# Adapter weights streamed in 2 MB tiles of four rows a partition, with the base weights added by TensorE

## Chip, core and metric

The kernel runs on one core of one Trainium2 chip. The metric is device time of one execution in microseconds; the runs before gave 383.08 to 383.27. The core has TensorE (PE, matrix products and transposes), VectorE (DVE) and ScalarE (ACT) for elementwise work, GpSimd (POOL), SyncE (SP), whose queue issues most transfers, and 16 DMA engines between HBM and the on-chip memory SBUF of 128 partitions. TensorE writes to the accumulation memory PSUM, in banks of 512 f32 columns.

## What is computed

A linear layer whose weights are a base plus a weighted sum of 32 quantized adapters, with a residual:

```python
# x (32, 64, 1024) f32; wq (32, 1024, 1024) int32; weight (1024, 1024) f32; bq (32, 1024) int32
dW = jnp.einsum('i,ijk->jk', scale * wscale, wq.astype(f32)) + jnp.dot(scale, wzp.astype(f32))
W = weight + dW
db = jnp.einsum('i,ij->j', scale * bscale, bq.astype(f32)) + jnp.dot(scale, bzp.astype(f32))
b = bias + db
x = x + jnp.einsum('bsi,oi->bso', x, W) + b
```

`wzp` and `bzp` are the same vector of 32 numbers (`_lenS`, here `zp`). The adapters `wq` are 134.2 MB, x and the output 8.4 MB each, the base weights 4.2 MB.

## The kernel before

The 1024 rows of W are taken in 16 units of 64 rows (`H`). In a unit, partition p = 4c + a holds rows 2c and 2c + 1 (`c` up to 31) of one group `a` of four groups of eight adapters. The step i of a unit loads adapters i, i + 8, i + 16 and i + 24 at once: one tile of 1 MB, 8 KB in each partition, from rows 32 MiB apart between neighbouring groups. Eight such tiles make a unit, 128 the kernel, and a ring of five places takes them.

SP issues four loads of x (2 MB each, 16 KB a partition) and then the tiles in order; tile t waits until tile t - 5 is summed. After the sixth tile of a unit it issues the load of the next unit's base weights into `stage`, in which every fourth partition (a = 0) holds two rows and the others zeros. ACT's queue issues, before its computing starts, the coefficients, the first `stage` load, and what the bias needs: three small columns, `bq` (32 rows of 4 KB) and the bias row.

VectorE sums: W = tile x coefficient + W (L244), one instruction a tile; the first of a unit adds to `stage` in place of W. W has two places, used in turn. POOL adds 1 to the diagonal of the staged weights (L199), which brings the residual into the product.

TensorE first transposes x (L267, ScalarE copies to `xT`) and computes the bias column (L275). Then a unit runs through `add_w` (L289): four matmuls with `fold` add the four groups of partitions and leave 128 partitions of 512 columns in PSUM; ScalarE copies this to `folded` with the zero-point term (L422); `turn_w` (L298) transposes it; ScalarE copies it to `WT` (L428). 32 matmuls with `xT` (L350) make the unit's 64 outputs for all 2048 tokens. ScalarE adds the bias (L433), TensorE turns the result back (L305), and ScalarE writes it into `y` over x (L438). TensorE takes its work in the written order: products of unit u, `add_w(u + 1)`, the first turning back, `turn_w(u + 1)`, the second.

The last unit is divided finer: `keep_warm` (L314) runs two matmuls whose result is not used after the last tile but one is summed; `add_last` (L323) folds in two halves, and ScalarE (L451, L454) and VectorE (L250, L252) each take one. Products (L382), turning back (L369) and VectorE's copies (L256) go by quarters, and each quarter is stored. All but the last 128 output columns are stored by one transfer that is issued behind the last tile.

Of the kernel before, what the change touches and what calls it, by code (L numbers as in the profile page):

```python
# [11 lines left out]
P = 128  # L12
H = P // 2
F = 4
G = P // F
BANK = 512
RING = 5
# [3 lines left out]
def cond_linear_residual(nc: bass.Bass, x, scale, wq, wscale, bq, bscale, zp, weight, bias, out):  # L21
# [7 lines left out]
    SLOT = 2 * IN  # L29
# [3 lines left out]
    assert Q == 4 and N % F == 0 and TT % X_TILE == 0 and NF > RING and H == 2 * G  # L33
# [8 lines left out]
    with ctx:  # L42
# [11 lines left out]
        WT = sb("WT", [P, 2, KT, H])  # L54
# [4 lines left out]
        fold = sb("fold", [P, G])  # L59
# [20 lines left out]
        stage_loaded = sem("stage_loaded")  # L80
# [3 lines left out]
        stage_zeroed = sem("stage_zeroed")  # L84
# [26 lines left out]

        b_rows = W[0:N + 1, 1, 0:OUT]
        bq_rows = W[0:N, 1, OUT:2 * OUT].bitcast(I32)

# [30 lines left out]
        def last_w_turned(s):  # L145
            return turn[:, 2 + (UNITS - 1 + s) % 2, 0:BANK // 2].rearrange("k (j r c) -> k j r c", r=2, c=G)

        def last_WT(s):
            return WT[:, (UNITS - 1) % 2, s * KT // 2:(s + 1) * KT // 2, :].rearrange("k j (c r) -> k j r c", r=2)

        def paired_rows(rows):
            return rows.rearrange("(c r) k -> c (r k)", r=2)

        @block.sync
        def _(sp):
# [26 lines left out]
        def _(pool):  # L182
            nc.gpsimd.memset(stage[:, :], 0.0).then_inc(stage_zeroed, 1)
            nc.gpsimd.memset(ident[:, :], 0.0).then_inc(zeroed, 1)
            nc.gpsimd.memset(pick[:, :, :], 0.0).then_inc(zeroed, 1)
            pool.wait_ge(zeroed, 2)
# [6 lines left out]
            pool.wait_ge(picked, F)  # L193
# [296 lines left out]
```

## Time and profile before

| | us |
|---|---|
| median of three runs | 383.11 (383.08 to 383.27) |
| the profiled execution, its own time | 382.98 |
| its span, first to last instruction | 380.8 |
| VectorE busy | 306.4 (80%) |
| TensorE busy | 306.2 (80%) |
| ScalarE busy | 74.8 (20%) |
| loads' queue (q1), of 16 DMA engines | 98.6% of the span |
| mean granted TensorE clock | 0.928 |

Busy times are sums over the span, and a kernel of several stages may have a different limit in each. The share of a DMA queue is the time its packets took, summed over the 16 engines, as a share of 16 spans; a little over 100% can stand there, since packets overlap. The chain that ended last is followed back from the last instruction, at each step to what released it. The granted clock of 1.00 is 2.4 GHz, 0.50 is 1.2 GHz.

### The profile page before, as it was taken

The numbers are of one execution on the slowest core, as the hardware profiler recorded it, in microseconds if no ns is written. First come the engines' busy times: TensorE is split into PE (matmuls) and PEld (weight loads), VectorE is DVE, ScalarE is ACT, GpSimd is POOL, SyncE is SP. The second block draws the span as 40 slices with busy tenths as digits, with TensorE's granted clock in tenths as the row PEclk, the third lists the DMA queues.
The fourth block names the chain that finished last, engine by engine and source line by source line (L and its number), as shares of the span: only waits on it lengthen the run. The fifth ranks groups of instructions, "written<-read, shape, count | busy, mean of one in ns | idle before, by whom it ended". The sixth has DMA issues, their size and how long they took to land.

```text
span 380.8 us, 3916 instructions
## 1 busy us (share of the span) xinstructions
PE 306.2 (80%) x1612; PEld 126.1 (33%) x1612; DVE 306.4 (80%) x146; ACT 74.8 (20%) x114; POOL 33.1 (9%) x44
## 2 busy tenths in 40 slices
PE   0981349997979798897979797969789696969996
PEld 0870313333324242333333232314232232323363
DVE  0018998998999898989899998989898989989701
ACT  1682010301212121203030211202121203021210
POOL 3000002010020202020202001020202020100000
PEclk9997557998989989898989899999999999999999
DMA  7999999999999999999999999999999999999994
GB/s 253 432 383 422 423 420 422 422 420 420 422 420 421 422 421 422 422 419 424 419 420 421 421 422 421 421 422 419 422 419 422 423 419 422 421 422 422 417 409 134
DMA packets 24595, 155.63 MB, mean 409 GB/s; under 512 B 3041, under 2 KB 5089, under 8 KB 7170
## 3 DMA queue, kind: packets, MB, share of 16 engines
q1 hardware_dynamic: 23904, 154.94, 98.6%
q10 hardware_dynamic: 674, 0.45, 0.4%
q8 instruction: 13, 0.21, 0.2%
q14 instruction: 4, 0.03, 0.0%
HBM read 146.99 MB, written 8.39 MB: 408 GB/s over the span
## 4 chain that ended last, share of the span: by engine, by line
DMA 69%; DVE 23%; PE 5%; issue 1%; SPq 1%; DVEq 0%; ACT 0%; ACTq 0%
DMA ring<-_itok_Bx4096x_dram 69%; DVE W L244 23%; PE acc L382 4%; SPq L163 1%; SPq L157 1%; PE acc L369 0%; PE turn L323 0%; PE acc L305 0%; ACT yT L461 0%; PE turn L334 0%; DVE y L256 0%; DVEq L241 0%; DVEq L243 0%; DVE zp_colf L223 0%; DVE b_coef L222 0%
## 5 line engine op out<-in xcount | busy, mean ns | idle before, releaser
L244 DVE SCALAR_TENSOR_TENSOR W<-ring,coef_f,W 128x2048 f32<-128x2048 int32 x112 | 263.4, 2352 | 23.8 <-DMA ring<-_itok_Bx4096x_dram 13.3
L350 PE MATMUL acc<-xT,WT 128*64 128x512 f32 x960 | 212.0, 600 | 4.6 <-ACT WT L428 4.6
L350 PEld LDWEIGHTS acc<-xT,WT 128*64 128x64 f32 x960 | 68.8, 138 | 138.4 <-issue 131.2
L433 ACT ACTIVATE yT<-acc,b_col 128x512 f32<-128x512 f32 x30 | 20.6, 687 | 189.8 <-PE acc L350 189.8
L199 POOL TENSOR_TENSOR stage<-stage,pick 128x32 f32<-128x32 f32 x32 | 29.9, 954 | 299.8 <-DMA stage<-in_L_cond_weight_dram 299.8
L289 PE MATMUL turn<-W,fold 128*32 128x512 f32 x120 | 23.4, 862 | 40.5 <-DVE W L244 40.5
L244 DVE SCALAR_TENSOR_TENSOR W<-ring,coef_f,stage 128x2048 f32<-128x2048 int32 x16 | 37.6, 2352 | 11.6 <-DMA ring<-_itok_Bx4096x_dram 11.6
L267 PE MATMUL turn<-ident,y 128*128 128x128 f32 x128 | 17.9, 295 | 11.6 <-DMA y<-in_x_dram 10.8
L305 PE MATMUL acc<-ident,yT 128*128 128x128 f32 x120 | 22.7, 321 | 0.0
L305 PEld LDWEIGHTS acc<-ident,yT 128*128 128x128 f32 x120 | 16.3, 165 | 18.5 <-issue 17.6
L422 ACT ACTIVATE folded<-turn,zp_sum 128x512 f32<-128x512 f32 x15 | 10.3, 687 | 54.2 <-PE turn L289 54.2
L289 PEld LDWEIGHTS turn<-W,fold 128*32 128x32 f32 x120 | 2.6, 119 | 52.8 <-DVE W L244 45.7
L267 PEld LDWEIGHTS turn<-ident,y 128*128 128x128 f32 x128 | 15.4, 152 | 13.9 <-issue 9.8
L411 ACT COPY xT<-turn 128x1024 f32<-128x1024 f32 x16 | 15.8, 1013 | 6.8 <-PE turn L267 6.5
L438 ACT COPY y<-acc 128x512 f32<-128x512 f32 x30 | 16.2, 600 | 0.0
L382 PE MATMUL acc<-xT,WT 128*64 128x256 f32 x128 | 14.5, 381 | 0.0
L298 PE MATMUL turn<-ident,folded 128*128 128x128 f32 x60 | 12.6, 348 | 2.2 <-ACT folded L422 2.2
L256 DVE COPY y<-acc 128x256 f32<-128x256 f32 x4 | 1.7, 425 | 14.8 <-PE acc L369 14.8
L275 PE MATMUL acc<-b_coef,W 33*64 33x1 f32 x64 | 3.6, 243 | 11.4 <-DVE W L225 11.4
L207 DVE TENSOR_TENSOR coef<-scale_all,wscale_all 128x32 f32<-128x32 f32 x1 | 0.2, 195 | 15.4 <-DMA zp_all<-in__lenS_dram 15.4
L428 ACT COPY WT<-turn 128x512 f32<-128x512 f32 x15 | 9.4, 627 | 14.3 <-PE turn L298 14.3
L298 PEld LDWEIGHTS turn<-ident,folded 128*128 128x128 f32 x60 | 8.7, 182 | 6.6 <-ACT folded L422 6.0
(35 smaller groups left out, 31.8 us busy)
## 6 DMA issues: line engine op xcount, KB each, us to landing
ring<-_itok_Bx4096x_dram SPq DMA_DIRECT2D x128, 1024.0 KB, 10.6
y<-in_x_dram SPq DMA_DIRECT2D x4, 2048.0 KB, 15.8
out_dram<-y SPq DMA_DIRECT2D x1, 7168.0 KB, 25.4
stage<-in_L_cond_weight_dram SPq DMA_DIRECT2D x15, 256.0 KB, 10.0
out_dram<-y SPq DMA_DIRECT2D x4, 256.0 KB, 3.1
stage<-in_L_cond_weight_dram ACTq DMA_DIRECT2D x1, 256.0 KB, 19.6
W<-in_itok_Bx_dram ACTq DMA_DIRECT2D x1, 128.0 KB
scale_all<-in_condB_scale_dram ACTq DMA_DIRECT2D x1, 16.0 KB, 9.1
```

Of the source, the lines that this page charges most:

```text
L199: nc.gpsimd.tensor_tensor(diag, diag, pick[:, 0, :], ALU.add).then_inc(resid_added, 1)
L244: nc.vector.scalar_tensor_tensor(out=part, in0=ring[:, t % RING, :], scalar=coef_f[:, i:i + 1], in1=part if i else stage[:, :], op0=ALU.mu ...
L267: mm = nc.tensor.transpose(x_turn(t)[:, k * P:(k + 1) * P], y[:, t, k * P:(k + 1) * P], ident[:, :])
L289: mm = nc.tensor.matmul(turn[j * G:(j + 1) * G, u % 2, :], fold[:, :], rows[:, j // 2, :, :], start=True, stop=True)
L298: mm = nc.tensor.transpose(turn[:, 2 + u % 2, m * P:(m + 1) * P], folded[:, m * P:(m + 1) * P], ident[:, :])
L305: mm = nc.tensor.transpose(acc[:, bank(u, b), t * P:(t + 1) * P], yT[:, b, t * P:(t + 1) * P], ident[:, :])
L350: mm = nc.tensor.matmul(acc[h * H:(h + 1) * H, bank(u, b), :], WT[:, u % 2, k, :], xT[:, k, at:at + BANK], start=(k == 0), stop=(k == KT - 1))
L382: mm = nc.tensor.matmul(acc[h * H:(h + 1) * H, last_bank(q), 0:BANK // 2], WT[:, (UNITS - 1) % 2, k, :], xT[:, k, at:at + BANK // 2], star ...
L411: nc.scalar.copy(xT[:, :, t * P:(t + 1) * P], x_turn(t).rearrange("k (j p) -> k j p", p=P)).then_inc(xT_ready, 1)
L422: nc.scalar.activation(folded[:, :], turn[:, u % 2, :], ACT.Identity, bias=zp_sum[:, 0:1]).then_inc(w_folded, 1)
L433: nc.scalar.activation(yT[:, b, :], acc[:, bank(u, b), :], ACT.Identity, bias=b_col[:, u:u + 1]).then_inc(yT_ready, 1)
L438: nc.scalar.copy(y_bank(u, b), as_bank(u, b)).then_inc(banks_free, 1)
```

## The change

A tile is now four rows of a unit in a partition: 16 KB a partition, 2 MB, from eight groups of four adapters (p = 8c + a, `c` up to 15, neighbouring groups 16 MiB apart). A unit is four tiles, the kernel 64, the ring three places. The last tile alone comes in two halves with a semaphore each, and is summed in two halves.

`W` has one place. The first tile of a unit is multiplied by its coefficient, without an addend; it waits for the fold of the unit before (`w_added`). The base weights no longer pass through VectorE: 64 rows of 4 KB are loaded into `wgt`, partitions 0 to 63, POOL adds the identity to the diagonal block, and TensorE adds them in PSUM: `begin_add` picks rows with the matrix `selected` (four matmuls, started before the sums are ready), and `add_groups` adds the folded groups on top (eight matmuls, since four rows of a partition go through two `fold` matrices of 32 columns). The load of `wgt` for the next unit is issued by ACT right after it has copied `folded`; only the first one stays among the loads at the start. `WT` has one place. The bias rows use `yT` instead of `W`. The two unused matmuls of `keep_warm` stand in `add_last`, behind `begin_add` and ahead of the last fold.

```diff
-F = 4
+R = 4
+F = P * R // H
 G = P // F
+C = 32
+S = C // G
-RING = 5
+RING = 3
...
-        W = sb("W", [P, 2, SLOT])
-        stage = sb("stage", [P, SLOT])
+        W = sb("W", [P, W_PLACES, SLOT])
+        wgt = sb("wgt", [H, IN])
...
-                sp.dma_start(ring[:, t % RING, :],
-                             wq[i:N:NF, u * H:(u + 1) * H, :].rearrange("a (c r) k -> c a (r k)", r=2)
-                             ).then_inc(tile_loaded[t % RING], 16)
-                if i == RING and u + 1 < UNITS:
-
-                    sp.wait_ge(summed, u * NF + 1)
-                    sp.dma_start(stage[0:P:F, :], paired_rows(weight[(u + 1) * H:(u + 2) * H, :])
-                                 ).then_inc(stage_loaded, 16)
+                src = wq[i:N:NF, u * H:(u + 1) * H, :]
+                if t + 1 < UNITS * NF:
+                    sp.dma_start(ring[:, t % RING, :], src.rearrange("a (c r) k -> c a (r k)", r=R)
+                                 ).then_inc(tile_loaded[t % RING], 16)
+                else:
+                    for r in range(0, R, 2):
+                        sp.dma_start(ring[:, t % RING, r * IN:(r + 2) * IN],
+                                     src.rearrange("a (c h r) k -> h c a (r k)", h=R // 2, r=2)[r // 2, :, :, :]
+                                     ).then_inc(tail_loaded if r else tile_loaded[t % RING], 16)
...
-            nc.gpsimd.memset(stage[:, :], 0.0).then_inc(stage_zeroed, 1)
...
-                pool.wait_ge(stage_loaded, 16 * (u + 1))
-                for r in range(2):
-                    at = r * IN + u * H + r
-                    diag = stage[:, at:at + H - 1:2]
-                    nc.gpsimd.tensor_tensor(diag, diag, pick[:, 0, :], ALU.add).then_inc(resid_added, 1)
+                pool.wait_ge(wgt_loaded, 16 * (u + 1))
+                diag = wgt[:, u * H:(u + 1) * H]
+                nc.gpsimd.tensor_tensor(diag, diag, ident[0:H, 0:H], ALU.add).then_inc(resid_added, 1)
...
+                if i == 0 and u >= W_PLACES:
+
+                    dve.wait_ge(w_added, u - W_PLACES + 1)
...
+                last = t + 1 == UNITS * NF
+                for r in range(0, R, 2) if last else [0]:
+                    cols = slice(r * IN, (r + 2) * IN) if last else slice(0, SLOT)
+                    part, ints = W[:, u % W_PLACES, cols], ring[:, t % RING, cols]
...
+                    if i == 0:
+                        nc.vector.tensor_scalar(part, ints, coef_f[:, i:i + 1], None, ALU.mult).then_inc(summed, 1)
+                    else:
+                        dve.wait_ge(summed, t)
+                        nc.vector.scalar_tensor_tensor(out=part, in0=ints, scalar=coef_f[:, i:i + 1], in1=part,
+                                                       op0=ALU.mult, op1=ALU.add).then_inc(summed, 1)
...
+            def begin_add(u, to, m0, m1):
+
+                for j in range(4):
+                    nc.tensor.matmul(to[j * C:(j + 1) * C, :], selected[:, j % 2, :],
+                                     every_other(wgt[:, :], j // 2)[:, m0:m1, :], start=True, stop=False)
+
+            def add_groups(u, to, m0, m1):
+
+                for s in range(S):
+                    for j in range(4):
+                        mm = nc.tensor.matmul(to[j * C:(j + 1) * C, :], fold[:, s, :],
+                                              every_other(sums_of(u, j % 2 * S + s), j // 2)[:, m0:m1, :],
+                                              start=False, stop=(s == S - 1))
+                mm.then_inc(w_added, 1)
...
+                begin_add(u, turn[:, u % 2, :], 0, KT // 2)
+                pe.wait_ge(summed, (u + 1) * NF)
+                add_groups(u, turn[:, u % 2, :], 0, KT // 2)
...
+                for h in range(2):
+                    begin_add(u, last_added(h), 2 * h, 2 * h + 2)
+
+                pe.wait_ge(summed, UNITS * NF + LAST_STEPS - 2)
                 pe.wait_ge(banks_free, (UNITS - 3) * PAIRS + 1)
                 for k in range(2):
                     nc.tensor.matmul(acc[:, last_bank(0), :], xT[:, k, 0:P], xT[:, k, 0:BANK], start=True, stop=True)
...
+                pe.wait_ge(summed, UNITS * NF + LAST_STEPS - 1)
+                for h in range(2):
+                    add_groups(u, last_added(h), 2 * h, 2 * h + 2)
...
-            act.wait_ge(stage_zeroed, 1)
-            act.dma_start(stage[0:P:F, :], paired_rows(weight[0:H, :])).then_inc(stage_loaded, 16)
+            act.dma_start(wgt[:, :], unit_rows(0)).then_inc(wgt_loaded, 16)
...
                 nc.scalar.activation(folded[:, :], turn[:, u % 2, :], ACT.Identity,
                                      bias=zp_sum[:, 0:1]).then_inc(w_folded, 1)
 
+                act.dma_start(wgt[:, :], unit_rows(u + 1)).then_inc(wgt_loaded, 16)
```

The instructions of three engines stand so. On SP's queue, from the loads of x to the second unit, before (`stage` is the place of the base weights):

```order
L157 DMA y<-in_x_dram 128x4096 x4
L163 DMA ring<-in_itok_Bx4096x_0_255_dram 128x1x2048 x6
L169 DMA stage<-in_L_cond_weight_dram 32x2048
L163 DMA ring<-in_itok_Bx4096x_0_255_dram 128x1x2048 x8
L169 DMA stage<-in_L_cond_weight_dram 32x2048
```

and after, up to the stores:

```order
L171 DMA y<-in_x_dram 128x4096 x4
L179 DMA ring<-in_itok_Bx4096x_0_255_dram 128x1x4096 x63
L183 DMA ring<-in_itok_Bx4096x_0_255_dram 128x1x2048 x2
L189 DMA out_dram<-y 2048x1x896
L192 DMA out_dram<-y 128x4x128 x4
```

The tiles stand there alone now. On ACT, around a unit's boundary, before (`folded`, `WT`, `yT` and `y` are the copies out of PSUM told above):

```order
L433 ACTIVATE yT<-acc,b_col 128x512 x2
L422 ACTIVATE folded<-turn,zp_sum 128x512
L428 COPY WT<-turn 128x8x2x32
L438 COPY y<-acc 128x4x2x64 x2
L433 ACTIVATE yT<-acc,b_col 128x512 x2
```

and after:

```order
L463 ACTIVATE yT<-acc,b_col 128x512 x2
L450 ACTIVATE folded<-turn,zp_sum 128x512
L453 DMA wgt<-in_L_cond_weight_dram 64x1024
L458 COPY WT<-turn 128x8x4x16
L468 COPY y<-acc 128x4x2x64 x2
```

The load of the base weights has come to stand between `folded` and `WT`. On PE, from a unit's fold to the next, before:

```order
L289 MATMUL turn<-W,fold 32x512 x4
L305 MATMUL acc<-ident,yT 128x128 x4
L298 MATMUL turn<-ident,folded 128x128 x4
L305 MATMUL acc<-ident,yT 128x128 x4
L350 MATMUL acc<-xT,WT 64x512 x32
```

and after:

```order
L307 MATMUL turn<-wgt,selected 32x512 x4
L314 MATMUL turn<-W,fold 32x512 x8
L339 MATMUL acc<-ident,yT 128x128 x4
L332 MATMUL turn<-ident,folded 128x128 x4
L339 MATMUL acc<-ident,yT 128x128 x4
L381 MATMUL acc<-xT,WT 64x512 x32
```

Four matmuls on the base weights stand ahead of the fold, and the fold has eight instead of four.

## Rows read from the trace of the kernel before

**Rows 1.** The page: busy time, the loads' queue, the chain that ended last

```profile
PE 306.2 (80%) x1612; PEld 126.1 (33%) x1612; DVE 306.4 (80%) x146; ACT 74.8 (20%) x114; POOL 33.1 (9%) x44
...
q1 hardware_dynamic: 23904, 154.94, 98.6%
...
DMA 69%; DVE 23%; PE 5%; issue 1%; SPq 1%; DVEq 0%; ACT 0%; ACTq 0%
```

**Rows 2.** Waits: engine, line, waited for: us in total, times, longest

```profile
PE turn L289 <- DVE W L244: 40.5, 14, 6.2
DVE W L244 <- DMA ring<-_itok_Bx4096x_dram: 24.9, 35, 7.6
```

**Rows 3.** DMA queues, 100 to 300 us: queue: packets, MB, share of 16 engines

```profile
DMA packets 11675, 84.22 MB, mean 421 GB/s; under 512 B 1401, under 2 KB 1401, under 8 KB 1401
...
q1 hardware_dynamic: 11666, 84.10, 101.1%
```

**Rows 4.** DMA queues, 10 to 18 us, while x is loaded

```profile
q1 hardware_dynamic: 223, 3.39, 98.9%
```

**Rows 5.** DMA queues, 18 to 24 us, x with the first load of `stage`

```profile
q1 hardware_dynamic: 158, 2.33, 90.8%
```

**Rows 6.** DMA queues, 25.6 to 27.8 us, the ring and ACT's queue (q10)

```profile
q1 hardware_dynamic: 67, 0.53, 82.9%
q10 hardware_dynamic: 50, 0.12, 19.2%
```

**Rows 7.** DMA issues of ACT's queue: KB each, us to landing

```profile
stage<-in_L_cond_weight_dram ACTq DMA_DIRECT2D x1, 256.0 KB, 19.6
W<-in_itok_Bx_dram ACTq DMA_DIRECT2D x1, 128.0 KB
```

**Rows 8.** Groups of VectorE by line and form: busy, mean ns | idle before

```profile
L244 DVE SCALAR_TENSOR_TENSOR W<-ring,coef_f,W 128x2048 f32<-128x2048 int32 x112 | 263.4, 2352 | 23.8 <-DMA ring<-_itok_Bx4096x_dram 13.3
...
L225 DVE TENSOR_SCALAR W<-W,bscale_col,zp_colf 32x1024 f32<-32x1024 int32 x1 | 0.8, 799 | 0.0
L215 DVE SCALAR_TENSOR_TENSOR coef_f<-coef,group,coef_f 128x8 f32<-128x8 f32 x3 | 0.7, 226 | 0.1
...
L211 DVE TENSOR_SCALAR coef_f<-coef,group 128x8 f32<-128x8 f32 x1 | 0.2, 233 | 0.0
```

**Rows 9.** The fold's line: ns min/median/max, first and last start

```profile
L289 PEld LDWEIGHTS turn<-W,fold x120: 106/109/155, 50.7 to 339.0; 128*32 128x32 f32 x120
```

**Rows 10.** Timeline of PE at two folds: start us, us, what [idle before]

```profile
153.06 1.91 PE L289 MATMUL turn<-W,fold 128*32 128x512 f32 x8 [2.12 <-DVE W L244]
...
157.49 13.95 PE L350 MATMUL acc<-xT,WT 128*64 128x512 f32 x64 [0.28 <-ACT WT L428]
...
338.99 1.07 PE L289 MATMUL turn<-W,fold 128*32 128x512 f32 x8 [3.31 <-DVE W L244]
...
340.87 0.66 PE L298 MATMUL turn<-ident,folded 128*128 128x128 f32 x4 [0.22 <-ACT folded L422]
...
342.24 13.95 PE L350 MATMUL acc<-xT,WT 128*64 128x512 f32 x64 [0.28 <-ACT WT L428]
```

**Rows 11.** Windows at these folds: engines' busy time, then PEclk, DMA share, GB/s

```profile
153.10:156.50 3.40, 3.40 (x16) 1.60 (x17) 3.17 (x2) 0.69 (x1) 0.00 (x0) 0.51 1.01 419
339.00:342.00 3.00, 2.74 (x20) 1.43 (x20) 2.73 (x2) 1.13 (x2) 0.00 (x0) 1.00 1.02 423
```

**Rows 12.** The chain that ended last, at the last tile: start us, us, what

```profile
346.45 9.93 DMA ring<-_itok_Bx4096x_dram
...
356.40 2.36 DVE W L244
...
358.81 1.07 PE turn L323 x16
```

**Rows 13.** Timeline of PE: the matmuls whose result is unused

```profile
356.35 1.98 PE L314 MATMUL acc<-xT 128*128 128x512 f32 x4 [0.16 <-DVE W L244]
```

**Rows 14.** Timeline: an issue by ACT

```profile
2.56 0.53 ACTq L402 DMA_DIRECT2D stage<-in_L_cond_weight_dram  x1
```

More of the change, by code:

```diff
@@ L28, in cond_linear_residual @@
     NB = OUT // P
-    SLOT = 2 * IN
+    SLOT = R * IN
+    W_PLACES = 1
+    LAST_STEPS = R // 2
     NF = N // F
@@ L58, in cond_linear_residual @@
         pick = sb("pick", [P, F, G])
-        fold = sb("fold", [P, G])
+        fold = sb("fold", [P, S, C])
+        selected = sb("selected", [H, 2, C])
         group = sb("group", [P, F])
@@ L145, in last_w_turned, with unit_rows, every_other, sums_of @@
         def last_w_turned(s):
-            return turn[:, 2 + (UNITS - 1 + s) % 2, 0:BANK // 2].rearrange("k (j r c) -> k j r c", r=2, c=G)
+            return turn[:, 2 + (UNITS - 1 + s) % 2, 0:BANK // 2].rearrange("k (j r c) -> k j r c", r=R, c=G)
         def last_WT(s):
-            return WT[:, (UNITS - 1) % 2, s * KT // 2:(s + 1) * KT // 2, :].rearrange("k j (c r) -> k j r c", r=2)
-        def paired_rows(rows):
-            return rows.rearrange("(c r) k -> c (r k)", r=2)
+            return WT[:, s * KT // 2:(s + 1) * KT // 2, :].rearrange("k j (c r) -> k j r c", r=R)
+        def unit_rows(u):
+            return weight[u * H:(u + 1) * H, :]
+        def every_other(rows, h):
+            return rows.rearrange("p (m h k) -> p h m k", h=2, k=P)[:, h, :, :]
+        def sums_of(u, r):
+            return W[:, u % W_PLACES, r * IN:(r + 1) * IN]
         @block.sync
@@ L278, in _ @@
             pe.wait_ge(xT_ready, TT)
-            pe.wait_ge(setup, 1)
+            pe.wait_ge(setup, S + 1)
+            def begin_add(u, to, m0, m1):
[3 more added lines that the diff above has]
+            def add_groups(u, to, m0, m1):
+                for s in range(S):
+                    for j in range(4):
[3 more added lines that the diff above has]
+                mm.then_inc(w_added, 1)
             def add_w(u):
-                pe.wait_ge(summed, (u + 1) * NF)
+                pe.wait_ge(resid_added, u + 1)
                 if u >= 2:
                     pe.wait_ge(w_folded, u - 1)
-                for j in range(4):
-                    rows = W[:, u % 2, j % 2 * IN:(j % 2 + 1) * IN].rearrange("p (m h k) -> p h m k", h=2, k=P)
-                    mm = nc.tensor.matmul(turn[j * G:(j + 1) * G, u % 2, :], fold[:, :], rows[:, j // 2, :, :],
-                                          start=True, stop=True)
-                mm.then_inc(w_added, 1)
+                begin_add(u, turn[:, u % 2, :], 0, KT // 2)
+                pe.wait_ge(summed, (u + 1) * NF)
+                add_groups(u, turn[:, u % 2, :], 0, KT // 2)
             def turn_w(u):
@@ L307, in turn_back, with add_last @@
                 mm.then_inc(y_turned, 1)
-            def keep_warm():
-                pe.wait_ge(summed, UNITS * NF - 1)
+            def add_last():
+                u = UNITS - 1
+                pe.wait_ge(resid_added, UNITS)
+                pe.wait_ge(w_folded, u)
+                for h in range(2):
+                    begin_add(u, last_added(h), 2 * h, 2 * h + 2)
+                pe.wait_ge(summed, UNITS * NF + LAST_STEPS - 2)
                 pe.wait_ge(banks_free, (UNITS - 3) * PAIRS + 1)
@@ L314, in keep_warm @@
                     nc.tensor.matmul(acc[:, last_bank(0), :], xT[:, k, 0:P], xT[:, k, 0:BANK], start=True, stop=True)
-            def add_last():
-                u = UNITS - 1
-                pe.wait_ge(summed, UNITS * NF)
-                for s in range(2):
-                    pe.wait_ge(w_folded, u - s)
-                    for j in range(4):
-                        rows = W[:, u % 2, j % 2 * IN:(j % 2 + 1) * IN].rearrange("p (m h k) -> p h m k", h=2, k=P)
-                        mm = nc.tensor.matmul(last_added(s)[j * G:(j + 1) * G, :], fold[:, :],
-                                              rows[:, j // 2, 2 * s:2 * s + 2, :], start=True, stop=True)
-                    mm.then_inc(w_added, 1)
+                pe.wait_ge(summed, UNITS * NF + LAST_STEPS - 1)
+                for h in range(2):
+                    add_groups(u, last_added(h), 2 * h, 2 * h + 2)
             def turn_last():
@@ L415, in _ @@
             act.wait_ge(b_taken, 1)
-            act.wait_ge(setup, 5)
+            act.wait_ge(setup, S + 5)
             def take_folded(u):
```

57 lines of the change are left out of this document (26 added, 31 removed).

## The prediction

> **What bounds the kernel now.** I read the page first. VectorE and TensorE are each busy for 80% of the span, but the loads' queue holds the 16 DMA engines for 98.6% of it, and the chain that ended last is 69% loads into `ring` [rows 1]. The list of waits agrees: in its sums VectorE waits for nothing but tiles, 24.9 us in 35 pieces, and TensorE's fold (L289) waits for VectorE's sums [rows 2]. So the stream of adapters sets the pace, VectorE follows it closely, and TensorE follows VectorE. The first fold starts at 50.7, the fifteenth at 339.0 [rows 9]: 288.3 us for 14 units, **20.59 us a unit**. A unit carries 8.39 MB of adapters and 0.26 MB of weights. By bytes that is 19.97 us for the ring and 0.62 us for `stage`. Behind the stream stands a tail: the last tile lands at 356.4, and 24.4 us of sum, fold, turns, products and store follow to 380.8 [rows 12].
>
> **The ring with 16 KB packets.** Before, a partition's piece of a tile is 8 KB, and 84.10 MB took 101.1% of 200 us: 416 GB/s of packet time [rows 3]. The trace has 16 KB pieces too, since x is loaded so: 3.39 MB in 98.9% of 8 us, 428 GB/s [rows 4]. If the ring takes that rate, it gains 3.0%, or 0.58 us a unit; that is one end. The other end is nothing: x is one connected region and VectorE summed nothing beside it, while a tile of the ring now comes from eight adapters and its writes meet VectorE's reads. I take the middle, **-0.29 us a unit, -4.6 us for 16 units**.
>
> **The weights on another queue.** Before, weight rows of 8 KB go to every fourth partition, fifteen times through SP's own queue. Now each unit's 64 rows of 4 KB go to partitions 0 to 63 through ACT's queue, beside the running ring. The trace holds two loads to compare with, both on ACT's queue (q10). The first `stage` load fell into x: x's packets kept 2.33 MB in 90.8% of 6 us, 428 GB/s, so it cost its bytes and no more [rows 5]. The second is the load of `bq`, the only large transfer left on that queue after `stage` [rows 7]: 32 rows of 4 KB to partitions 0 to 31. In the 2.2 us around it the ring moved only 0.53 MB, and its packets ran at 0.53 MB in 82.9% of 2.2 us, 291 GB/s in place of 416 [rows 6]. At the stream's 421 GB/s [rows 3] 0.53 MB is 1.26 us, so 0.12 MB of `bq` cost 0.94 us, three times their share of 0.29. The new weight load looks like the second: rows of 4 KB, in neighbouring partitions, beside the ring. Its ends: 0.62 us if it costs its bytes, 0.94 us if twice the rows in twice the partitions run side by side, 2.0 us if cost goes by bytes. Nearest is the `bq` row; I take 1.3 us, nearer 0.94 than 2.0, since each small packet now stands beside a ring packet of twice the size. That is 0.68 us more than now, **+10.9 us for 16 loads**. Nothing hides it, because the queue has no idle time.
>
> What the `bq` row shows is a slowed ring and not why. The Trainium skill, in "SBUF — State Buffer", section "Door 1: The DMA port swizzle", says that partitions 0 to 63 lie behind only 8 of the 16 ports by which DMA enters SBUF, some 218 GB/s together. By that rule a load of 0.262 MB fills these ports for 1.2 us, an estimate from that page, and with 1.2 in place of 1.3 the time would be 390.6 instead of 392.2. The even cost of `stage`, on every fourth partition, agrees with it; the slowing of nearly all ring packets beside `bq`, on all engines, is more than it says.
>
> **VectorE.** A sum of 2048 columns takes 2352 ns, one of 8 columns 226 [rows 8]: 1.042 ns a column, so 4096 columns take 4.49 us. The first tile of a unit is now a plain multiplication by the coefficient. Its nearest row is the bias multiplication from integers, 799 ns for 1024 columns beside 233 for 8 [rows 8], so 2.5 us; at worst it is as slow as a sum. A unit is then 3 x 4.49 + 2.5 = 16.0 us, or 18.0 at worst. As there is one place for sums, this waits for the fold: all four tiles of the next unit queue behind it on VectorE, and SP's next issue behind them. The fold now has 8 matmuls in place of 4: 1.07 us becomes about 1.9 at a granted clock of 1.00, and 1.91 becomes some 3.6 at 0.51 [rows 10, 11]. The loop is about 18 us, at worst 22 with its gaps, against 20.3 to 21 of loading: covered, unless both bad ends meet. The ring keeps two tiles (9.8 us) in flight while one is summed, so the stall does not drain it.
>
> **TensorE.** A unit from fold to the end of its products takes 339.0 to 356.2, 17.2 us [rows 10]. Four more folds and four additions of weights, which run before the sums are ready, add some 1.9 us: 19.1 at full clock, below the loading time. Where the clock is granted at 0.51 after the wait it takes 18.4 now, from 153.1 to 171.4 [rows 10, 11], and some 21 then, as long as the stream needs; but the wait of 2.1 us before that drop shrinks. I put it at zero, under cover of the stream. ACT's extra issue (0.53 us [rows 14]) stands between `folded` and `WT`, under the turning of `folded`, which takes longer (0.66 us [rows 10]); `resid_added` is due 14 us after its load was issued. POOL loses its filling of `stage`. All of these at zero under the same cover.
>
> **The tail.** VectorE ends a tile 2.35 us after it lands; a 2 MB tile needs 4.49. The last tile comes in two halves, but tile 62 keeps VectorE for 4.5 us and the halves follow at 2.35 each: 9.3 us after tile 62 landed, while the last half lands 4.9 after it. The last sum thus ends 4.4 us after the last landing, where it was 2.36 [rows 12]: **+2.1 us**. The last folds double: 1.07 us for both halves [rows 12] becomes 1.9, **+0.85**. The two matmuls that keep TensorE busy (1.98 us [rows 13]) now come after the last additions of weights, about when the last half is summed: between 0 and +0.9. I take 0 here, since a slower stream gives TensorE that time; without the slower stream it is 0.9.
>
> **The sum**, against the profiled execution's own 382.98 (span 380.8 and 2.2 around it; the median of the three is 383.11): -4.6 + 10.9 + 2.1 + 0.85 = +9.2, so **392.2 us**, 2.4% slower.
>
> **Rivals.** First, the weight load costs no more than its bytes, like `stage` in [rows 5]; for it speaks that this is also a load of weights on ACT's queue, against it the row size and the partitions. Then -4.6 + 0 + 2.95 + 0.9 = -0.8: 382.2; with the ring's full gain 377.6, with none 386.8. The point from which it decides: the change breaks even where a load costs about 0.7 us. Second, the loop of sum, fold and next sum becomes the bound: the multiplication as slow as a sum and the fold at half clock give some 22 us a unit, 1.5 more than now, times 15 and with the tail 408. For it speaks the clock of 0.51 in [rows 11], against it the bias row and the shorter wait. Third, the order of addresses: neighbouring partitions now lie 16 MiB apart in the adapters and eight take turns, before 32 MiB and four. Were the ring halved by that, a unit would take 40 us and the kernel some 700. Against it stands the ring's own 421 GB/s at 32 MiB. The Trainium skill, in "DMA: Bandwidth & Descriptors", section "Latency and other measured facts", has copies with rows 4 and 8 MiB apart at half rate; the ring before does not obey it.
>
> **How the numbers follow.** Forecast 0.66, first rival 0.22, second 0.10, third 0.02. The forecast's own bounds (a load at 0.94 to 2.0, the ring at 0 to -0.58) reach from about 384 to 402, mostly 387 to 399. The first rival lies around 382. Range 380 to 402: it leaves out the lowest part of the first rival and the second and third, some 0.2. A difference under 0.2% (0.8 us) cannot be told from none here. Faster: most of the first rival and a little of the forecast, 0.17. Same: 0.08. Slower: 0.75.
>
> **What would show it.** In the profile after: a distance of folds of about 21 us where 20.3 would mean cheap loads; dips of GB/s once a unit, with the queue's share still full, and ring packets slower in them; outside of them a rate near 427; a first tile of 2.5 us; tile sums of 4.49; a last sum ending 4.4 us after the last landing. The forecast is wrong if the folds stand 20.3 us apart or less, or if DMA's share falls in the middle (then VectorE or TensorE sets the pace).

## The result, and the profile after

| kernel | median, us | lowest to highest | ratio to the kernel before |
|---|---|---|---|
| before | 383.19 | 383.08 to 383.47 | |
| changed | 679.16 | 670.65 to 684.34 | 1.765 [1.753, 1.776] |

The forecast was 392.2 us with a range of 380 to 402. The kernel takes 1.77 times as long, far outside. The profiled execution is the slowest of the four, 684.34 us with a span of 682.4 (the median is 679.16); no reading below hangs on this 1%.

The page first. These rows answer to [rows 1] (busy time, DMA and GB/s in 40 slices, the loads' queue, the chain that ended last):

```profile
PE 357.6 (52%) x1884; PEld 138.3 (20%) x1884; DVE 260.0 (38%) x89; ACT 81.3 (12%) x114; POOL 45.2 (7%) x32
...
DMA  8999999999999999999999999999999999999994
GB/s 334 288 217 219 213 218 215 215 218 213 221 209 222 215 214 223 214 224 218 226 223 224 225 221 226 222 225 225 224 225 225 226 226 224 226 225 228 230 392 149
...
q1 hardware_dynamic: 14112, 151.00, 95.7%
...
DMA 81%; DVE 13%; PE 3%; another core or an unknown queue 1%; SPq 0%; issue 0%; ACT 0%; DVEq 0%; ACTq 0%
```

VectorE fell from 80% of the span to 38%, TensorE from 80% to 52%: no engine sets the pace. The loads' queue still fills its engines (95.7%), as before, and yet only some 220 GB/s pass where 421 did [rows 3]. The queue is not idle, it is slow. GB/s says when: at the start and at the stores (392) the chip moves data fast, in between it is at half rate in every slice, with no dip that comes once a unit.

The waits, which answer to [rows 2] (engine, line, waited for: us in total, times, longest):

```profile
DVE W L267 <- DMA ring<-_itok_Bx4096x_dram: 288.8, 48, 8.9
...
PE turn L314 <- DVE W L267: 257.5, 15, 18.2
...
DVE W L264 <- DMA ring<-_itok_Bx4096x_dram: 92.1, 16, 16.4
```

VectorE's wait for tiles was 24.9 us; now it is 288.8 and 92.1 in its two lines. All tiles are waited for, the first ones of a unit (L264) no more than the others. The wait for the fold, which I had feared as a rival, appears nowhere here.

The DMA queues in three stretches: 100 to 300 us (answers to [rows 3]), 10 to 18 us while x is loaded ([rows 4]), and 28 to 45 us, the first tiles of the ring:

```profile
DMA packets 3287, 43.35 MB, mean 217 GB/s; under 512 B 400, under 2 KB 400, under 8 KB 720
...
q1 hardware_dynamic: 2881, 41.96, 97.3%
...
q1 hardware_dynamic: 224, 3.41, 99.4%
...
q1 hardware_dynamic: 230, 3.51, 96.4%
```

41.96 MB in 97.3% of 200 us is 216 GB/s of packet time (bytes over the time that the packets took), where it was 416. In the same kernel x takes 3.41 MB in 99.4% of 8 us, 429 GB/s, unchanged. Both come in pieces of 16 KB a partition on the same queue. The ring is slow from its first tiles on: 3.51 MB in 96.4% of 17 us, 214 GB/s, while the queue of the weights carries almost nothing.

VectorE's groups by form, which answer to [rows 8], and the fold's line, which answers to [rows 9] (last column but one: first and last start):

```profile
L267 DVE SCALAR_TENSOR_TENSOR W<-ring,coef_f,W 128x4096 f32<-128x4096 int32 x47 | 210.8, 4485 | 288.6 <-DMA ring<-_itok_Bx4096x_dram 288.6
L264 DVE TENSOR_SCALAR W<-ring,coef_f 128x4096 f32<-128x4096 int32 x16 | 37.7, 2353 | 92.1 <-DMA ring<-_itok_Bx4096x_dram 92.1
```

```profile
L314 PEld LDWEIGHTS turn<-W,fold x272: 110/154/178, 72.0 to 660.8; 128*32 128x32 f32 x136
```

The timeline around one fold and the last folds, which answer to [rows 10], [rows 12] and [rows 13] (start us, us, what):

```profile
268.04 4.49 DVE L267 SCALAR_TENSOR_TENSOR W<-ring,coef_f,W 128x4096 f32<-128x4096 int32 x1 [5.01 <-DMA ring<-_itok_Bx4096x_dram]
...
272.58 3.64 PE L314 MATMUL turn<-W,fold 128*32 128x512 f32 x16 [17.60 <-DVE W L267]
...
276.29 0.47 ACTq L453 DMA_DIRECT2D wgt<-in_L_cond_weight_dram  x1
...
623.29 3.26 PE L314 MATMUL turn<-W,fold 128*32 128x512 f32 x16 [17.29 <-DVE W L267]
...
655.11 3.78 PE L353 MATMUL acc<-xT 128*128 128x512 f32 x4 [10.55 <-DVE W L267]
```

The engines' terms came as worked out (in brackets): a sum of 4485 ns (4.49 us), a first tile of 2353 ns (2.5), a fold of 3.64 us at half clock (3.6; after a wait of 17.60 us the clock is granted at 0.50 from 272.6 to 276.2), ACT's issue of 0.47 (0.53). The two unused matmuls, at a granted clock of 0.50 after a wait of 10.55 us, take 3.78 us from 655.11 on and hold up the last fold until 658.82, while the last sum ended at 657.68. The fold of the fifteenth unit starts at 623.29, the first at 72.0: 551.3 us for 14 units, 39.4 a unit, where 20.59 was [rows 9] and 21.0 was forecast. So 263 us of the 301.6 by which the span grew are 14 units of a half-rate ring. The first fold comes 21.3 us later, and behind the last of these folds stand 59.1 us in place of 41.8; this is the same stream ahead of and behind the 14 units.

### The profile page after: what moved, and what is told of

Its sections match the earlier page's. It is cut to its first block, busy times and chain, and to the rows that moved or that the text cites. A ratio compares the mean times of both kernels' runs of the same rounds, so it can differ in the third digit from the quotient of the medians.

```text
span 682.4 us, 4270 instructions
## 1 busy us (share of the span) xinstructions
PE 357.6 (52%) x1884; PEld 138.3 (20%) x1884; DVE 260.0 (38%) x89; ACT 81.3 (12%) x114; POOL 45.2 (7%) x32
## 3 DMA queue, kind: packets, MB, share of 16 engines
q1 hardware_dynamic: 14112, 151.00, 95.7%
HBM read 146.99 MB, written 8.39 MB: 228 GB/s over the span
## 4 chain that ended last, share of the span: by engine, by line
DMA 81%; DVE 13%; PE 3%; another core or an unknown queue 1%; SPq 0%; issue 0%; ACT 0%; DVEq 0%; ACTq 0%
DMA ring<-_itok_Bx4096x_dram 81%; DVE W L267 12%; PE acc L411 2%; DVE W L264 2%; PE acc L353 1%; PE turn L314 0%; SPq L171 0%; PE acc L398 0%; PE acc L339 0%; SPq L179 0%; ACT yT L491 0%; PE turn L365 0%; DVE y L278 0%; DVE zp_colf L243 0%
## 5 line engine op out<-in xcount | busy, mean ns | idle before, releaser
L267 DVE SCALAR_TENSOR_TENSOR W<-ring,coef_f,W 128x4096 f32<-128x4096 int32 (+1 forms) x49 | 215.5, 4397 | 288.9 <-DMA ring<-_itok_Bx4096x_dram 288.8
L314 PE MATMUL turn<-W,fold 128*32 128x512 f32 (+1 forms) x272 | 56.0, 975 | 257.5 <-DVE W L267 257.5
L381 PEld LDWEIGHTS acc<-xT,WT 128*64 128x64 f32 x960 | 68.7, 138 | 144.9 <-issue 131.2
L212 POOL TENSOR_TENSOR wgt<-wgt,ident 64x64 f32<-64x64 f32 x16 | 43.1, 2693 | 597.5 <-DMA wgt<-in_L_cond_weight_dram 597.5
L264 DVE TENSOR_SCALAR W<-ring,coef_f 128x4096 f32<-128x4096 int32 x16 | 37.7, 2353 | 92.1 <-DMA ring<-_itok_Bx4096x_dram 92.1
L314 PEld LDWEIGHTS turn<-W,fold 128*32 128x32 f32 x272 | 10.0, 156 | 294.2 <-DVE W L267 272.0
L289 PEld LDWEIGHTS turn<-ident,y 128*128 128x128 f32 x128 | 17.9, 168 | 14.6 <-issue 10.9
L307 PE MATMUL turn<-wgt,selected 64*32 64x512 f32 (+1 forms) x136 | 17.9, 602 | 4.8 <-POOL wgt L212 4.8
L458 ACT COPY WT<-turn 128x512 f32<-128x512 f32 x15 | 16.6, 1106 | 13.7 <-PE turn L332 13.7
L297 PE MATMUL acc<-b_coef,yT 33*64 33x1 f32 x64 | 3.6, 243 | 20.9 <-DVE yT L245 20.9
L411 PEld LDWEIGHTS acc<-xT,WT 128*64 128x64 f32 x128 | 9.0, 137 | 4.8 <-issue 0.3
```

Source lines behind the costliest of these rows:

```text
L212: nc.gpsimd.tensor_tensor(diag, diag, ident[0:H, 0:H], ALU.add).then_inc(resid_added, 1)
L264: nc.vector.tensor_scalar(part, ints, coef_f[:, i:i + 1], None, ALU.mult).then_inc(summed, 1)
L267: nc.vector.scalar_tensor_tensor(out=part, in0=ints, scalar=coef_f[:, i:i + 1], in1=part, op0=ALU.mult, op1=ALU.add).then_inc(summed, 1)
L289: mm = nc.tensor.transpose(x_turn(t)[:, k * P:(k + 1) * P], y[:, t, k * P:(k + 1) * P], ident[:, :])
L307: nc.tensor.matmul(to[j * C:(j + 1) * C, :], selected[:, j % 2, :], every_other(wgt[:, :], j // 2)[:, m0:m1, :], start=True, stop=False)
L314: mm = nc.tensor.matmul(to[j * C:(j + 1) * C, :], fold[:, s, :], every_other(sums_of(u, j % 2 * S + s), j // 2)[:, m0:m1, :], start=False, ...
```

## The experiments

What halves the ring? Since x moves as fast as ever, neither the queue nor the size of a piece can be the whole cause. Left are the distance of 16 MiB between neighbouring partitions (the third rival), and the form in which the source is walked: `"a (c r) k -> c a (r k)"` is now 16 rows `c` of 8 pieces `a`, where it was 32 rows of 4. The loads of weights beside it were a third candidate, against which the stretch 28 to 45 us already speaks.

### Distance against walk: four kernels

**One connected block.** Each tile but the last is a connected region of 2 MB, walked as 128 rows, and all else stays.

```diff
-                    sp.dma_start(ring[:, t % RING, :], src.rearrange("a (c r) k -> c a (r k)", r=R)
+                    flat = wq.rearrange("n o k -> (n o) k")[t * P * R:(t + 1) * P * R, :]
+                    sp.dma_start(ring[:, t % RING, :], flat.rearrange("(p r) k -> p (r k)", r=R)
```

> The changed kernel, with each tile of the ring (all but the last) read from one connected block of 2 MB, partition by partition, 16 KB a partition as before; the sums are then over other rows than they should be. Theory A (dealing): the ring is slow because a source walked as 16 rows of 8 adapters gives the DMA engines partitions in an order in which they get in each other's way on the SBUF side; a source walked as 128 rows does not, so the time falls to 385 to 396 us (the forecast's other terms) and a 16 KB packet from 1196 ns to 611 to 625. Theory B (addresses): slow because eight adapters lie 16 MiB apart; then also 385 to 396. Theory C (size): packets of 16 KB beside VectorE's work are slow in themselves, or the ring with the weight loads on ACT's queue is; then it stays at 670 to 684.

Measured: 405.30 us (404.97 to 406.43), ratio 1.059 [1.057, 1.061]. The half rate is gone with the source alone. The time is above the 385 to 396 expected; the runs on the weight loads below deal with that excess.

**The same block, walked as 16 x 8.** The same 2 MB, the pieces of neighbouring partitions 256 KB apart.

```diff
-                    sp.dma_start(ring[:, t % RING, :], src.rearrange("a (c r) k -> c a (r k)", r=R)
+                    flat = wq.rearrange("n o k -> (n o) k")[t * P * R:(t + 1) * P * R, :]
+                    sp.dma_start(ring[:, t % RING, :], flat.rearrange("(a c r) k -> c a (r k)", a=F, r=R)
```

> As e1_one_block, the same connected 2 MB for each tile, but walked as 16 rows of 8 pieces (pieces 256 KB apart, rows 16 KB apart), so the walk has the shape of the changed kernel and none of its distances. Wrong rows are summed. Theory A (dealing): slow again, 660 to 690 us, some 217 GB/s. Theory B (addresses 16 MiB apart): 385 to 396. Theory C (size): 670 to 684.

Measured: 681.83 us (one run). Its queues from 100 to 300 us:

```profile
DMA packets 3266, 43.01 MB, mean 215 GB/s; under 512 B 400, under 2 KB 400, under 8 KB 720
...
q1 hardware_dynamic: 2860, 41.62, 97.2%
```

That is the changed kernel's row, from a block without any 16 MiB in it.

**32 x 4, with the 16 MiB.** Two units share 128 rows, so that a tile is 32 rows of 4 adapters, which still lie 16 MiB apart.

```diff
-                    sp.dma_start(ring[:, t % RING, :], src.rearrange("a (c r) k -> c a (r k)", r=R)
+                    first = u % 2 * (N // 2) + i
+                    wide = wq[first:first + 3 * NF + 1:NF, u // 2 * 2 * H:(u // 2 + 1) * 2 * H, :]
+                    sp.dma_start(ring[:, t % RING, :], wide.rearrange("a (c r) k -> c a (r k)", r=R)
```

> The changed kernel with tiles of 128 rows from four adapters 16 MiB apart, walked as 32 rows of 4 adapters, 16 KB a partition; every adapter row is still read once, but summed in wrong places. Theory A (dealing): 385 to 396 us, since the walk has the shape of the kernel before. Theory B (addresses): adapters lie 16 MiB apart as in the changed kernel, so it stays slow, 500 to 690. Theory C (size): 670 to 684.

Measured: 406.07 us (404.84 to 406.84), ratio 1.060 [1.058, 1.062]. Its queues from 100 to 300 us:

```profile
q1 hardware_dynamic: 5293, 77.19, 96.3%
q10 hardware_dynamic: 777, 2.59, 4.2%
```

The far source is as fast as the connected block. The distance does nothing that these runs can tell; the walk makes the difference.

**The kernel before, walked as 16 x 8.** 8 KB packets, 1 MB tiles, weights through SP: only the tile's source is changed.

```diff
-                             wq[i:N:NF, u * H:(u + 1) * H, :].rearrange("a (c r) k -> c a (r k)", r=2)
+                half = wq[i // 2:N:NF // 2, (2 * u + i % 2) * G:(2 * u + i % 2 + 1) * G, :]
+                             half.rearrange("a (c r) k -> c a (r k)", r=2)
```

> The kernel before, 1 MB tiles with 8 KB a partition, with one thing changed: a tile is 32 rows of eight adapters 16 MiB apart, walked as 16 pairs of rows of 8 adapters; sums are of wrong rows. Theory A (dealing): slow, 650 to 700 us, an 8 KB packet near 600 ns. Theory B (addresses): slow as well. Theory C (size): 383.

Measured: 636.19 us (one run), a little under the 650 to 700 expected. Its queues from 100 to 300 us:

```profile
q1 hardware_dynamic: 6501, 46.86, 101.3%
```

46.86 MB in 101.3% of 200 us is 231 GB/s. The walk alone takes the kernel before from 383 to 636 us. The size of the packets is cleared.

### Which walks are slow, and whether the issuer matters

**64 x 2** and **32 x 4 in the connected block**, the edit of the second kernel above with `a=2` and with `a=F // 2`:

```diff
+                    sp.dma_start(ring[:, t % RING, :], flat.rearrange("(a c r) k -> c a (r k)", a=2, r=R)
```

> As e2_block_16x8 (connected 2 MB a tile, wrong rows), walked as 64 rows of 2 pieces. Theory A, with the outer count of 16 as what deals eight neighbouring partitions to each engine: fast, 400 to 410 us. If any walk of two levels with few inner pieces is slow: over 600.

Measured: 404.39 us (one run).

```diff
+                    sp.dma_start(ring[:, t % RING, :], flat.rearrange("(a c r) k -> c a (r k)", a=F // 2, r=R)
```

> As e2_block_16x8 and e9, walked as 32 rows of 4 pieces in the same connected 2 MB. Theory A: fast, 400 to 410 us, as e3 with its adapters 16 MiB apart. If short distances inside the block make e2 slow (pieces 256 KB apart there, 512 KB here): over 500.

Measured: 404.94 us (one run). So 128, 64 x 2 and 32 x 4 lie within a microsecond of each other, and 16 x 8 alone is at 682. From 128 rows to 32 nothing changes; between 32 and 16 the time jumps.

**GpSimd issues.** The changed kernel's own sources, issued by GpSimd; the weights go as 128 rows of 2 KB to all partitions (that form is told below).

```diff
-                sp.dma_start(...)
+                nc.gpsimd.dma_start(ring[:, t % RING, :], src.rearrange("a (c r) k -> c a (r k)", r=R)
+                             ).then_inc(tile_loaded[t % RING], 16)
```

> The changed kernel with its own sources (16 rows of 8 adapters, nothing left out), spread weight loads as in e6, and the loads of x and of the ring issued by GpSimd instead of SP. If the order in which partitions are dealt to the engines belongs to SP's way of issuing, the ring is fast: 383 to 390 us. If the walk of the source decides whoever issues: 640 to 690.

Measured: 675.61 us (673.89 to 676.68), ratio 1.762 [1.759, 1.766]. The row of its ring from 100 to 300 us:

```profile
q0 software_dynamic: 2972, 43.22, 97.6%
```

That is 221 GB/s of packet time: whichever engine issues, the ring is at half rate.

**Two issuers.** Even tiles by SP, odd ones by GpSimd, so that two walks run side by side.

```diff
+                if t % 2:
+                    continue
...
+            for t in range(1, UNITS * NF, 2):
+                nc.gpsimd.dma_start(ring[:, t % RING, :], src.rearrange("a (c r) k -> c a (r k)", r=R)
```

> The changed kernel with its own sources (16 rows of 8 adapters, nothing left out) and spread weight loads; even tiles are issued by SP and odd ones by GpSimd, so that two tiles are in flight on two queues at different places of their walk. Theory A with engines that walk in step and meet: two walks at different places relieve it, 390 to 560 us. If the 16 x 8 walk is slow in itself, whatever goes on beside it: 640 to 690.

Measured: 652.27 us (647.04 to 653.91), ratio 1.699 [1.691, 1.706]. Its queues from 100 to 300 us:

```profile
q0 software_dynamic: 1539, 22.33, 48.9%
q1 hardware_dynamic: 1543, 22.45, 48.8%
```

Each walk took half of the engines' time and moved half of the bytes: 44.78 MB in 97.7% of 200 us, 229 GB/s. The theory had been that the engines meet because they march in step through one tile, and that a second walk, at another place, would relieve it widely. It relieved it by 3 to 4%. So this expectation missed. The test is weaker than planned, though, since the two queues were often at work by turns: of the twenty stretches of 10 us between 100 and 300 us, seven had one queue with 70% or more of the engines' time, and there 223 GB/s passed on average; in the nine in which each queue had at least 35% it was 238. Whether the engines wait for each other, and where, is not settled by it.

### The rest of the forecast, with the walk repaired

The 32 x 4 walk gives the other terms a chance to show, at 406 us where 392 was forecast.

**No weight loads.** 32 x 4, and the loads of the units after the first are left out.

```diff
-                act.dma_start(wgt[:, :], unit_rows(u + 1)).then_inc(wgt_loaded, 16)
...
-                pool.wait_ge(wgt_loaded, 16 * (u + 1))
+                pool.wait_ge(wgt_loaded, 16)
+                pool.wait_ge(w_folded, u)
```

> As e3_32x4_far (fast ring, 406 us), but the base weights are loaded once at the start and not per unit, so units after the first add stale weights. Theory D (loads): the 13 us by which e3 and e1 lie over the forecast are the per-unit weight loads, at 1.9 to 2.0 us each in place of the 1.3 forecast; without them 406 - 15 x 1.95 = 377, and folds about 19.8 us apart. Theory E (stall): the time goes to the one place for sums, VectorE's wait for the fold and the ring of three; then removing loads saves only their bytes, 15 x 0.62, and leaves 395 to 398.

Measured: 381.29 us (378.92 to 385.21), ratio 0.998 [0.995, 1.001]. That is between the 377 of theory D and the 395 to 398 of theory E, nearer to the first. Its queues from 100 to 300 us, and TensorE's third to sixth and fifteenth fold:

```profile
q1 hardware_dynamic: 5837, 85.04, 100.4%
```

```profile
95.17 1.92 PE L317 MATMUL turn<-W,fold 128*32 128x512 f32 x16
...
114.61 1.92 PE L317 MATMUL turn<-W,fold 128*32 128x512 f32 x16
...
134.07 1.92 PE L317 MATMUL turn<-W,fold 128*32 128x512 f32 x16
...
153.80 1.92 PE L317 MATMUL turn<-W,fold 128*32 128x512 f32 x16 [0.20 <-DVE W L270]
...
331.00 1.92 PE L317 MATMUL turn<-W,fold 128*32 128x512 f32 x16
```

Between the 32 x 4 kernel with the loads (406.07) and this one fifteen loads make 24.8 us, 1.65 each. The ring's packet rate is 85.04 MB in 100.4%, 423.5 GB/s against 416, a gain of 1.8% where I took half of 3.0%. And a new bound shows: three folds in a row stand without any idle time before them, 19.45 us apart. Without the loads TensorE itself sets the pace there. From the fifth to the fifteenth fold a unit takes 19.69 us, with short waits for VectorE in some units and none in others: there TensorE and the stream are about equal. So 1.65 is a lower bound for what a load costs the ring.

**Spread loads.** 32 x 4 with the loads, each of the 64 rows cut in two halves of 2 KB, which go to all 128 partitions; POOL, `selected` and the order of x's blocks follow.

```diff
-        wgt = sb("wgt", [H, IN])
+        wgt = sb("wgt", [P, IN // 2])
...
-            return weight[u * H:(u + 1) * H, :]
+            return weight[u * H:(u + 1) * H, :].rearrange("o (h k) -> (o h) k", h=2)
```

> As e3_32x4_far, but each unit's weights are loaded as 128 rows of 2 KB to all 128 partitions instead of 64 rows of 4 KB to partitions 0 to 63; selection matrices and the order of column blocks are adapted. Same bytes, same queue. Theory D with the place as cause: a load costs its bytes, 0.62 us, so 384 to 387 us and no dip beyond the bytes. If the small packets on a second queue are the cause and not the place: 400 to 410, since the packets are half as large and twice as many. Theory E: 403 to 408.

Measured: 387.56 us (384.83 to 391.98), ratio 1.011 [1.008, 1.014]. The same bytes, on all partitions, cost 18.5 us less; the time is just above the 384 to 387 expected for the place as cause, and far from 400.

**The last tile too.** In all 32 x 4 kernels so far the two halves of the last tile still went 16 x 8. These two kernels repair it, with spread loads and with the change's own loads.

```diff
-                                     src.rearrange("a (c h r) k -> h c a (r k)", h=R // 2, r=2)[r // 2, :, :, :]
+                                     wide.rearrange("a (c h r) k -> h c a (r k)", h=R // 2, r=2)[r // 2, :, :, :]
```

> As e6_spread_loads, with the last tile's two halves also walked as 32 rows of 4 adapters; e6 had left them at 16 rows of 8. In the trace of e5 the 2 MB of these halves passed at some 215 to 250 GB/s where 428 is the rate around them, 4 to 5 us lost. Theory A gives e11 = e6 - 4.9 = 382.7 us, within 0.5% of the kernel before: the first rival's 382.2 for a load that costs its bytes. If the dip at the end belongs to the stores or to the last unit's work instead, it stays at 386 to 389.

Measured: 385.58 us (383.97 to 388.32), ratio 1.007 [1.004, 1.009].

> As e3_32x4_far (weights as 64 rows of 4 KB to partitions 0 to 63), with the last tile's halves walked as 32 rows of 4 adapters too. Theory A: 406.1 - 4.9 = 401.2. The difference to e11, 18.5 us over 15 loads, is then the price of the place of the loads, 1.2 us each beyond their bytes; the forecast had 0.68. If the end's dip is not the walk: 405 to 407.

Measured: 403.52 us (402.41 to 405.03), ratio 1.054 [1.052, 1.056]. Both gained less than the 4.9 us expected: 2.0 and 2.55. The timeline of the first of them shows where about half of the rest went:

```profile
350.61 9.20 DVE L278 SCALAR_TENSOR_TENSOR W<-ring,coef_f,W 128x4096 f32<-128x4096 int32 x3 [1.00 <-DMA ring<-_itok_Bx4096x_dram]
...
358.34 1.07 PE L318 MATMUL turn<-wgt,selected 128*32 128x256 f32 x16
359.34 1.98 PE L364 MATMUL acc<-xT 128*128 128x512 f32 x4
361.26 1.93 PE L325 MATMUL turn<-W,fold 128*32 128x256 f32 x32
```

VectorE's last sums end at 359.81, but the last fold starts at 361.26, 1.45 later: TensorE is still at the products of the unit before until 358.4, and then at the additions of weights and at the two unused matmuls, which stand ahead of the fold in its order. No version tried is clearly faster than the kernel before: the quickest, which leaves out the weight loads, has the ratio 0.998 [0.995, 1.001]. Those with the changed kernel's own sources stay above 647 us. A kernel that computes everything with a 32 x 4 walk (units of 128 rows, for instance) was not built.

## Why the prediction was wrong

**The step that failed is the rate of the ring.** The prediction took "the ring with 16 KB packets" between 416 and 428 GB/s and chose -4.6 us. Its upper row was x, whose packets have the same size, on the same queue. But a load of x is walked as 128 rows (16 KB out of every 64 KB, so not one connected region, as the prediction says), and the ring became 16 rows of 8. I noted that the sources differ, and counted it only as a reason to take half of the gain. The measured rate is 216 GB/s. With 8.39 MB a unit that is 38.8 us, and with the weights the 39.4 that the folds show. So the term is about +18.9 us a unit in place of -0.29. Its worse end was "no gain": that the ring could become slower had no place in the sum, and this term alone decided. Neither of the two signs that the prediction named for being wrong appeared: the folds did not come closer than 20.3 us, and DMA's share did not fall. A full queue at half rate was not among its signs.

**The third rival had the size, and only a part of the cause.** It gave some 700 us, at a chance of 0.02, for an order of addresses in which neighbouring partitions lie 16 MiB apart and eight adapters take turns. The connected block at 682 and the far 32 x 4 walk at 406 refute the distance from both sides; the eight pieces that take turns are a part of the walk that was found. The copies between HBM tensors at half rate with rows 4 and 8 MiB apart (the Trainium skill, "DMA: Bandwidth & Descriptors", section "Latency and other measured facts") have no counterpart here: at 16 MiB the 32 x 4 ring runs at 400 GB/s beside the weight loads and 424 without. I weighed the right observable, half of the rate, and priced it low by [rows 3]; but 421 GB/s at 32 MiB speaks against the distance only, and says nothing on eight pieces in place of four. That the rival's time came near is luck as far as the distance goes.

**What halves the rate** is shown as far as this: a source of 16 outer rows and 8 pieces, whatever the packet (8 or 16 KB), the distance (256 KB or 16 MiB), and the issuer. Why is argued only. The measured 216 GB/s is half of 429. The Trainium skill gives some 218 GB/s for 8 of the 16 ports of SBUF ("SBUF — State Buffer", section "Door 1: The DMA port swizzle"), and says that for a plain transfer to 128 partitions every engine writes the partitions of one port ("DMA: Bandwidth & Descriptors", section "The descriptor swizzle"). If with 16 rows each engine takes one row, it writes eight neighbouring partitions, which by the table of that first section lie behind two ports that another engine shares; half of the ports would work at a time, if the engines go in step. The number fits. But the trace names no engine for a packet, two queues gained only 3 to 4%, and the kernel before at 16 x 8 reached 231, more than 218. Nor does any run part the reading side from the writing side, since a walk sets the order of both. Where the engines meet stays open.

**The weight load was mis-sized.** The forecast gave 1.3 us a load, bounds 0.94 to 2.0, and counted sixteen; only fifteen run beside the ring, since the first stands at the start as before. In the 32 x 4 kernel (tail not repaired) one load falls into 230.5 to 236.5 us. Its queues there:

```profile
q1 hardware_dynamic: 121, 1.77, 87.1%
q10 hardware_dynamic: 80, 0.26, 14.3%
```

At 423.5 GB/s the ring alone would have moved 1.77 MB in 4.18 us, so the load cost 1.82 of the 6. The two last kernels agree: 403.52 - 385.58 = 17.9 us over fifteen loads, 1.2 more for each than a spread load. And a spread load costs little beyond its bytes, which are 0.62 us: 387.56 - 381.29 = 6.3 us gives 0.42 each as a lower bound, and the queues of the spread kernel with the repaired tail, from 100 to 300 us, give 0.69:

```profile
q1 hardware_dynamic: 5637, 82.10, 97.1%
q10 hardware_dynamic: 1440, 2.62, 3.4%
```

Beside ten loads (2.62 MB) the ring moved 2.94 MB less than without any, 6.9 us at 425 GB/s. So the excess over the bytes is 1.2 us where I took 0.68, near the end "cost goes by bytes" of the `bq` row [rows 6]. That partitions 0 to 63 are the reason is well supported: the same bytes lose the excess as rows of 2 KB on all partitions, and `stage` cost only its bytes as rows of 8 KB on every fourth partition [rows 5]. Rows of 4 KB on partitions spread out were not run. The estimate of 1.2 us in all, worked out from the Trainium skill ("SBUF — State Buffer", section "Door 1: The DMA port swizzle"), is too low by 0.6: in those 6 us ring packets ran at 339 GB/s (1.77 MB in 87.1%).

**The other terms** can be read from the 32 x 4 kernel with the change's own loads and a repaired tail, 403.5 us against 392.2. Its first fold, the fifteenth and the last, with the unused matmuls:

```profile
52.96 3.64 PE L318 MATMUL turn<-W,fold 128*32 128x512 f32 x16 [3.54 <-DVE W L271]
...
356.57 2.86 PE L318 MATMUL turn<-W,fold 128*32 128x512 f32 x16 [1.76 <-DVE W L271]
...
377.22 1.98 PE L357 MATMUL acc<-xT 128*128 128x512 f32 x4
379.13 1.93 PE L318 MATMUL turn<-W,fold 128*32 128x256 f32 x32
```

- The first fold starts 2.2 us later than before. This has the size of the longer last sum of a unit (4.49 us in place of 2.35), which the forecast booked once, in its tail.
- The tail of VectorE is right: three sums of 9.20 us in one piece behind the landing of the last whole tile, as worked out (9.3). They end at 378.06.
- The last fold takes 1.93 us (1.9 forecast), but starts at 379.13, 1.1 late: the unused matmuls, taken at 0 with an upper end of 0.9, cost that.
- VectorE's stall for the fold is there (waits of about 2 to 4 us once a unit for the folds) and did not drain the ring, whose queues hold 100% of the engines. It is covered, as forecast.
- TensorE needs 19.45 us a unit (forecast 19.1). Beside the loads it is covered; without them it is about as long as the stream.

Counted by folds, the profiled execution is 12.1 us over the forecast (span 402.1, where the forecast means 390.0). The 14 units from the first to the fifteenth fold take 303.6 us, 21.69 each where 20.98 were forecast: 9.9 over. The load's 0.52 makes 7.3 of that. The ring's gain makes about 1: in bytes it was 1.1% (85.04 MB against 84.10 in the same 200 us), where 1.5% was taken. The remaining 1.6 stay open. The start and the end together are 2.2 over, of which the unused matmuls make 1.1.

**The first rival**, a load that costs its bytes, gave 382.2. The spread loads make it real: 385.6, 3.4 more. Its folds, and the window behind the first of them (us, busy time of PE, PEld, DVE, ACT and POOL, PEclk, DMA share, GB/s):

```profile
52.08 3.64 PE L325 MATMUL turn<-W,fold 128*32 128x512 f32 x16 [3.54 <-DVE W L278]
76.25 1.90 PE L325 MATMUL turn<-W,fold 128*32 128x512 f32 x16
...
115.58 1.92 PE L325 MATMUL turn<-W,fold 128*32 128x512 f32 x16 [0.51 <-DVE W L278]
...
299.40 1.92 PE L325 MATMUL turn<-W,fold 128*32 128x512 f32 x16 [0.71 <-DVE W L278]
319.64 1.92 PE L325 MATMUL turn<-W,fold 128*32 128x512 f32 x16 [0.71 <-DVE W L278]
339.88 1.92 PE L325 MATMUL turn<-W,fold 128*32 128x512 f32 x16 [0.72 <-DVE W L278]
```

```profile
50.00:60.00 10.00, 5.76 (x24) 1.75 (x26) 6.13 (x3) 1.77 (x2) 0.00 (x0) 0.50 1.00 409
```

The late folds stand 20.24 us apart (20.30 was worked out). The first two stand 24.2 apart: from 50 to 60 us the clock is granted at 0.50, and the second fold has no idle time before it, so TensorE set the pace of that unit. Counted by folds, the profiled execution is 4.2 us over the rival's sum. The first three units, to 115.58, make 2.6 of that, the eleven behind them 1.0, the start and the end together 0.6. The late last fold adds little here, since the rival's sum holds 0.9 of its 1.45 us. **The second rival** (the loop as the bound, 408) did not come up: the multiplication took 2353 ns, about half of a sum.

## What to carry to other kernels

A rate that one transfer shows belongs to its walk: before a tile's shape is changed, write down into how many outer rows and pieces its source falls, and if no transfer of the trace has that form, give the term the bounds of a full-rate and a half-rate ring and look at one run first. In these runs 32 outer rows or more were good and 16 were not. A small load beside a saturated stream should be spread over all partitions; here, on half of them, it cost about three times its bytes.

## What the runs showed of the hardware

- 16 outer rows of 8 pieces move at 216 to 231 GB/s with the queue full; 32 x 4, 64 x 2 and 128 rows at about 400 beside the weight loads, and 32 x 4 at 424 without them. The busy share of the engines does not tell the two apart (97.3% and 96.3% of the ring's queue); only MB do.
- A distance of 16 MiB between neighbouring partitions costs nothing that these runs can tell: 406.07 us against 404.94 for the same walk of a connected block.
- 256 KB of weights as 64 rows of 4 KB into partitions 0 to 63 cost 1.82 us of the ring's time, and as 128 rows of 2 KB, on all partitions, 0.42 to 0.69.
- A multiplication of 128 x 4096 integers by a coefficient takes 2353 ns, the same with an addend 4485.
